# Graph network on one core: regrouped layer boundaries, last normalisation, gated unit and record batches

**Profile.** The page is one execution under the profiler, slowest core; times in us unless marked ns, Lnnn a source line. Parts: engine busy times, 40 slices in busy tenths (PEclk is TensorE's granted clock), DMA queues, the critical chain, the costliest instruction groups (busy, mean ns, idle before and its releaser), DMA issues. The chain is left out here.

```text
span 1319.9 us, 33529 instructions
## 1 busy us (share of the span) xinstructions
PE 1016.6 (77%) x9033; PEld 714.1 (54%) x9033; DVE 1107.4 (84%) x5312; ACT 836.7 (63%) x2640; POOL 862.7 (65%) x899
## 2 busy tenths in 40 slices
PE   1247675676678989899798889888887988988873
PEld 0101010011058889888576668666776866766752
DVE  8969997999976767666569988999989799899857
ACT  5648684767630000012379987989879799798743
POOL 1077777577777777576177777777777777777510
PEclk9855555656558989899569985999879599698755
DMA  9001000000010000012355554555555455555201
GB/s 321 1 22 23 18 22 18 18 18 22 17 28 19 23 19 19 17 45 73 111 152 154 149 144 130 154 143 148 145 141 149 132 151 149 137 154 145 68 0 25
DMA packets 98994, 113.01 MB, mean 86 GB/s; under 512 B 27873, under 2 KB 82940, under 8 KB 98812
## 3 DMA queue, kind: packets, MB, share of 16 engines
q0 software_dynamic: 35584, 56.95, 16.3%
q1 hardware_dynamic: 61436, 45.59, 13.0%
q10 hardware_dynamic: 1792, 8.36, 1.5%
HBM read 89.23 MB, written 21.58 MB: 84 GB/s over the span
## 5 line engine op out<-in xcount | busy, mean ns | idle before, releaser
L426 POOL DMA_INDIRECT edge_records<-record_ring,row_i x416 | 407.1, 979 | 209.8 <-issue 124.1
L1071 POOL DMA_INDIRECT row_ring<-target_rows,rec_ring x464 | 447.0, 963 | 143.0 <-issue 125.0
L361 PE MATMUL ps_counts<-dst_hot,src_hot 128*128 128x500 bf16 x416 | 192.1, 575 | 125.2 <-ACT src_hot L491 50.3
L361 PEld LDWEIGHTS ps_counts<-dst_hot,src_hot 128*128 128x128 bf16 x416 | 28.1, 105 | 288.7 <-ACT src_hot L491 214.2
L1166 ACT ACTIVATE by_src<-neg,score 128x128 f32<-128x128 bf16 x464 | 160.0, 393 | 27.2 <-DVE hidden_relu L1235 23.8
L1134 PE MATMUL ps_sum<-row_ring,edge_weight 128*128 128x65 f32 x928 | 170.5, 313 | 0.4
L1158 ACT ACTIVATE turn<-ps_turn 128x512 bf16<-128x512 bf16 x232 | 138.0, 595 | 44.9 <-PE ps_turn L1100 43.2
L1109 PE MATMUL ps_hid<-parts_of_pair,turn 128*128 128x145 bf16 x1392 | 165.1, 249 | 0.2
L745 DVE TENSOR_SCALAR dst_hot<-iota_cols,column_in_window 128x500 bf16<-128x500 f16 x416 | 149.5, 400 | 17.4 <-issue 17.4
L1152 ACT ACTIVATE edge_weight<-by_src,shift 128x128 f32<-128x128 f32 x464 | 157.6, 387 | 0.0
L1218 DVE TENSOR_TENSOR hidden_sum<-ps_hid,row_ring 128x290 f32<-128x290 f32 x232 | 105.3, 454 | 55.0 <-PE ps_hid L1111 36.8
(11 more groups left out here) (255 smaller groups left out, 2178.4 us busy)
## 6 DMA issues: line engine op xcount, KB each, us to landing
parts_of_pair<-source_rows SPq DMA_DIRECT2D x232, 108.8 KB
edge_records<-pad_records ACTq DMA_DIRECT2D x8, 986.0 KB, 12.4
rec_ring<-edge_records SPq DMA_DIRECT2D x58, 136.0 KB
row_ring<-target_rows,rec_ring POOLq DMA_INDIRECT x464
edge_records<-record_ring,row_i POOLq DMA_INDIRECT x416
attr_ring<-in_attr SPq DMA_DIRECT2D x26, 112.0 KB
source_rows<-adjacency SPq DMA_DIRECT2D x25, 108.8 KB
target_rows<-adjacency SPq DMA_DIRECT2D x25, 104.5 KB
```

The lines of the kernel that those rows point to most:

```text
L361: last = nc.tensor.matmul(ps_c[s][:], src_hot[:, s, j, :], dst_hot[:, s, j, :], start=(j == 0), stop=(j == 1))
L426: pool.indirect_dma_start(table[:, :], bass.IndirectOffsetOnAxis(ap=row_i[:, t:t + 1], axis=0), ring[:, j % SLOTS, k, :], None).then_inc(s ...
L1071: pool.indirect_dma_start(rows[:, t, :], None, qtable[:, :], bass.IndirectOffsetOnAxis(ap=rec[:, t, 0:1].bitcast(I32), axis=0)).then_inc(g ...
```

**Starting point.**

| what | before |
|---|---|
| median of 3 runs | 1323.38 us (1322.9 to 1323.86) |
| profiled execution, its own time | 1322.51 us |
| profiled execution, span | 1319.9 us |
| PE, DVE, ACT, POOL busy | 77%, 84%, 63%, 65% |
| granted TensorE clock, mean | 0.774 |
| first gather of the layers 1, 2, 3 starts, last gather ends | 392.0, 474.1, about 552, 628.4 us |
| scatter of records (POOL L426): first, last starts | 66.2, 621.0 us |
| first record read of the attention | 652.2 us |
| gated unit: first instruction, last of VectorE ends | 1267.1, 1316.9 us |

**Task.**

```python
h = relu(layernorm(x))
h = relu(gcn_conv(h, W0, b0)); h = relu(gcn_conv(h, W1, b1)); x = x + gcn_conv(h, W2, b2)
    # gcn_conv: D^-1/2 (A + I) D^-1/2 (h W) + b
h = relu(layernorm(x))
# attention over the edges, softmax grouped by source node, then a gated unit:
feat   = concat(h[src], edge_attr, h[dst])
scores = relu(feat @ W_att1.T + b) @ W_att2.T + b
msg    = segment_sum(softmax_by_src(scores) * (h @ W_lin.T + b)[dst], src)
gi, gh = h @ W_ih.T + b_ih, msg @ W_hh.T + b_hh
r, z   = sigmoid(gi_r + gh_r), sigmoid(gi_z + gh_z)
n      = tanh(gi_n + r * gh_n)
x      = x + where(has_edges, (1 - z) * n + z * msg, h)
```

**Change tried.** Five things are done. (1) In the counting stage a shared batch comes every 15 pairs and there are 14 of them; ScalarE signals the first part before it writes the copy of it, and its wait for VectorE's remainder stands one pair later. (2) ScalarE writes the first bfloat16 part of the first layer's input. (3) The first two output tiles of every layer are gathered together; in layers two and three from the 20 tiles that are ready while the layer ahead finishes, and from the last five at the end. (4) The second normalisation goes by pairs of tiles, and the tables follow 5 tiles behind. (5) The gated unit goes by groups of five tiles, unrolled; GpSimd does the last three operations of four of the five groups, and no longer the sum of x and h.

```diff
-    LAG = 8
+    PAIRS = [slice(a, min(a + 2, NB)) for a in range(0, NB, 2)]
+    LAG = 5
...
-    EARLY, FIRST = 2, 10
-    shared = range(EARLY, EARLY + len(range(FIRST, NP + 2, BATCH)))
+    EARLY, FIRST, EVERY = 2, 8, 15
+    BESIDE = (2, 10, 18), (2, 10, 18), (2, 8)
+    shared = range(EARLY, EARLY + len(range(FIRST, NP - 4, EVERY)))
...
-                    nc.scalar.activation(parts_in_ring(j)[:, :, 0, :], attr_in[:, j % ASLOTS, :, :], ACT.Copy)
-                    nc.scalar.activation(parts_in_ring(j)[:, :, 3, :], attr_in[:, j % ASLOTS, :, :], ACT.Copy).then_inc(first_part, 1)
-                j = shared_at(i, 3)
+                    nc.scalar.activation(parts_in_ring(j)[:, :, 0, :], attr_in[:, j % ASLOTS, :, :], ACT.Copy).then_inc(first_part, 1)
+                j = shared_at(i, 2)
+                if j is not None:
+                    nc.scalar.activation(parts_in_ring(j)[:, :, 3, :], attr_in[:, j % ASLOTS, :, :], ACT.Copy)
+                j = shared_at(i, 4)
                 if j is not None:
                     act.wait_ge(rest_ready, j - EARLY + 1)
...
+                if b % SC == SC - 1:
+                    act.wait_ge(h_made, b + 1)
+                    gs = slice(b + 1 - SC, b + 1)
+                    nc.scalar.activation(h3[0][:, gs, 0, :], h[:, gs, :], ACT.Copy).then_inc(h_high, 1)
...
+            for g in range(GROUPS):
+                pe.wait_ge(finished, (g + 1) * SC)
+                for m in range(2):
+                    gather(0, m, g * SC, (g + 1) * SC)
+            turn(0)
             for layer in range(3):
-                done, h_in = layer * NB, h3[layer % 2]
-                for m in range(NB + 2 if layer < 2 else NB + LAG + 1):
...
+                if layer < 2:
+                    after = done + NB
+                    pe.wait_ge(finished, after + NB - 5)
+                    bank_free(after)
+                    gather(layer + 1, 0, 0, 10)
+                    turn(after - 1)
+                    gather(layer + 1, 0, 10, NB - 5)
+                    multiply(after - 2)
+                    bank_free(after + 1)
+                    gather(layer + 1, 1, 0, 10)
+                    multiply(after - 1)
+                    gather(layer + 1, 1, 10, NB - 5)
+                    pe.wait_ge(finished, after + NB)
+                    for m in range(2):
+                        gather(layer + 1, m, NB - 5, NB)
+                    turn(after)
...
             for g in range(GROUPS):
-                v.wait_ge(h_made, (g + 1) * SC)
-                ch.link(nc.vector.tensor_copy(part[0], h[:, gs, :]))
+                v.wait_ge(h_high, g + 1)
...
-                if m >= SC + 1 and (m - SC - 1) % SC == 0 and (m - SC - 1) // SC < GROUPS:
-                    norm_begin((m - SC - 1) // SC)
+                for g, gs in enumerate(PAIRS):
+                    if m == gs.stop + 1:
+                        norm_begin(g)
+                    if m == gs.stop + 2:
+                        norm_end(g)
...
# gated unit
+        def rest(eng, ch, g, finished):
+            t = t1[:, of(g), :]
+            ch.link(eng.tensor_tensor(t, t, h[:, of(g), :], ALU.subtract))
+            ch.link(eng.tensor_tensor(t, t, has[:, of(g)].unsqueeze(2).to_broadcast([P, G, D]), ALU.mult))
+            eng.tensor_tensor(xh[:, of(g), :], xh[:, of(g), :], t, ALU.add).then_inc(finished, 1)
...
-            nc.gpsimd.tensor_tensor(xh[:], x[:], h[:], ALU.add).then_inc(added, 1)
+            for g in range(GROUPS - 1):
+                pool.wait_ge(blended, g + 1)
+                rest(nc.gpsimd, ch, g, finished)
...
+            ch.link(nc.vector.tensor_tensor(xh[:], x[:], h[:], ALU.add))
+            for g in range(GROUPS):
+                ps = ps_g[g % 2]
+                v.wait_ge(made, g + 1)
+                nc.vector.tensor_tensor(rz[:, of(g), :], gi[:, of(g), 0:2 * D], ps[:, 0:G, 0:2 * D], ALU.add).then_inc(summed, 1)
+                if g >= 1:
+                    finish(g - 1)
+                v.wait_ge(gated, g + 1)
+                t = t1[:, of(g), :]
+                ch.link(nc.vector.scalar_tensor_tensor(t, rz[:, of(g), 0:D], 1.0, ps[:, 0:G, 2 * D:3 * D], ALU.add, ALU.mult))
+                nc.vector.scalar_tensor_tensor(nn[:, of(g), :], t, 0.5, gi[:, of(g), 2 * D:3 * D], ALU.mult, ALU.add).then_inc(pre_n, 1)
+            finish(GROUPS - 1)
+            v.wait_ge(blended, GROUPS)
+            rest(nc.vector, ch, GROUPS - 1, last_finished)
```

More of the change, by code:

```diff
@@ L288, in front @@
     we_r, we_p = p_rest[:, 0, :], tmp2[:].rearrange("p s d -> p (s d)").bitcast(BF16)[:, 0:3 * HW].rearrange("p (k c) -> p k c", k=3)
-    assert AC % 2 == 0 and 3 * HW + 1 + 2 * QL <= (LAG + 1) * BN
+    assert AC % 2 == 0 and 3 * HW + 1 + 2 * QL <= (LAG + 2) * BN
     def parts_of(i):
@@ L344, in front @@
     assert E // PAIR == NP - 1
-    EARLY, FIRST = 2, 10
-    shared = range(EARLY, EARLY + len(range(FIRST, NP + 2, BATCH)))
+    EARLY, FIRST, EVERY = 2, 8, 15
+    BESIDE = (2, 10, 18), (2, 10, 18), (2, 8)
+    shared = range(EARLY, EARLY + len(range(FIRST, NP - 4, EVERY)))
     def shared_at(i, after):
         i -= FIRST + after
-        return EARLY + i // BATCH if i >= 0 and i % BATCH == 0 and EARLY + i // BATCH in shared else None
+        return EARLY + i // EVERY if i >= 0 and i % EVERY == 0 and EARLY + i // EVERY in shared else None
     def parts_in_ring(j):
@@ L527, in _ @@
                     keep_tables(m - LAG - 2)
-                if m >= SC + 1 and (m - SC - 1) % SC == 0 and (m - SC - 1) // SC < GROUPS:
-                    g = (m - SC - 1) // SC
-                    act.wait_ge(var2, g + 1)
-                    nc.scalar.activation(st2[:, g % 2, 2, :], st2[:, g % 2, 1, :], ACT.Sqrt).then_inc(std2, 1)
+                for g, gs in enumerate(PAIRS):
+                    if m == gs.stop + 1:
+                        n = gs.stop - gs.start
+                        act.wait_ge(var2, g + 1)
+                        nc.scalar.activation(st2[:, g % 2, 2, 0:n], st2[:, g % 2, 1, 0:n], ACT.Sqrt).then_inc(std2, 1)
         @block.tensor
@@ L604, in _ @@
             pe.wait_ge(wloaded, 16 * NW)
-            for layer in range(3):
-                done, h_in = layer * NB, h3[layer % 2]
-                for m in range(NB + 2 if layer < 2 else NB + LAG + 1):
[L608 to L629, removed]
@@ new lines, in gather, with bank_free @@
+            def gather(layer, m, first, end):
+                for b in range(first, end):
+                    last = nc.tensor.matmul(ps_agg[(layer * NB + m) % 2][:].rearrange("p (k d) -> p k d", k=3),
+                                            adj[:, b * AC + m * BN:b * AC + m * BN + P], h3[layer % 2][:, b, :, :],
+                                            start=(b == 0), stop=(b == NB - 1))
+                if end == NB:
+                    last.then_inc(gathered, 1)
+            def bank_free(n):
+                if n >= 2:
+                    pe.wait_ge(summed, n - 1)
@@ new lines, in turn, with multiply @@
+            def turn(n):
+                pe.wait_ge(summed, n + 1)
+                if n >= 1:
+                    pe.wait_ge(turned_c, n)
+                nc.tensor.transpose(ps_t[:], agg[:, n % 2, :], ident[:]).then_inc(turned, 1)
+            def multiply(n):
+                pe.wait_ge(turned_c, n + 1)
+                pe.wait_ge(finished, NB + n)
+                nc.tensor.matmul(ps_o[:], agg_t[:, n % 2, :], keep["wg"][:, n // NB, :], start=True, stop=True).then_inc(multiplied, 1)
+            for g in range(GROUPS):
+                pe.wait_ge(finished, (g + 1) * SC)
+                for m in range(2):
+                    gather(0, m, g * SC, (g + 1) * SC)
@@ L630, in _ @@
+            turn(0)
+            for layer in range(3):
+                done = layer * NB
+                for m in range(2, NB):
+                    bank_free(done + m)
+                    gather(layer, m, 0, NB)
+                    turn(done + m - 1)
+                    multiply(done + m - 2)
+                    if layer == 2 and LAG <= m:
                         node_turn(m - LAG)
@@ L632, in _ @@
                         node_tables(m - LAG - 1)
+                if layer < 2:
[14 more added lines that the diff above has]
+                    turn(after)
+            for m in range(NB, NB + LAG + 1):
+                if m == NB:
+                    turn(3 * NB - 1)
+                if m <= NB + 1:
+                    multiply(2 * NB + m - 2)
+                if m < NB + LAG:
+                    node_turn(m - LAG)
+                node_tables(m - LAG - 1)
         @block.vector
@@ L876, in norm_begin @@
             def norm_begin(g):
[L878 to L879 removed]
+                gs, s = PAIRS[g], st2[:, g % 2, :, 0:PAIRS[g].stop - PAIRS[g].start]
+                n = gs.stop - gs.start
+                v.wait_ge(finished, 3 * NB + gs.stop)
                 ch.link(nc.vector.tensor_reduce(s[:, 0, :], x_sb[:, gs, :], AX.X, ALU.add))
```

(126 more changed lines are left out.)

44 lines of the change are left out of this document (9 added, 35 removed).

**Effect.** New time over old: 0.9694, so faster.

The changed kernel takes 1282.17 us, median of four runs (1279.29 to 1284.99), beside 1323.14 us of the kernel before on the same chips: ratio 0.9694, 95% interval 0.9668 to 0.972. It is 41 us faster. The profiled execution took 1279.29 us with a span of 1277.3 us.

The account below looks back on a forecast made before the run. It took VectorE to bound the counting and TensorE the changed gated unit, with attention unchanged. Counting minus 10, first layer minus 4, boundaries minus 3, behind the last gather minus 5, gated unit minus 17: minus 39, 1284 us, range 1274 to 1298.

Parts of the forecast that it names:

- Counting, predicted minus 10: Counting stage: VectorE's eleven waits of about 1 us mostly go, 11 us; one more shared batch adds about 1 us.
- GpSimd, at about 20 us a batch, can just follow a batch every 15 pairs: Counting stage: GpSimd, needing about 20 us a batch, keeps up with the closer batches; no cost put on it.
- First layer, predicted minus 4: Start of layer one: one VectorE cast less in each of five groups, second tile's 25 matmuls hidden; 4 us less.
- Boundaries, predicted minus 3: Two layer boundaries: 2.6 us of gathers move into TensorE's idle 3.5 us, last tile's chain slightly delayed; 1.5 us less each.
- Behind the last gather, predicted minus 8 and 3 given back: After layer three's gathers: three tiles of tables fewer, short normalisation, 8 us less; small operations and earlier tables return 3.
- the short normalisation: Behind the last gather: a short normalisation remaining there, forecast with three tiles of tables fewer to save 8 us together.
- Gated unit, predicted minus 17: Gated unit: 53 us becomes 34 by operations on five tiles, TensorE then bounding; GpSimd may cost 2; 17 us less.
- The opening 3.5 us ... go: Start of the gated unit: the 3.5 us where VectorE's tiny operation lasts as long as GpSimd's sum disappear.
- The price for GpSimd's twelve operations: Gated unit: GpSimd's twelve operations may hold VectorE up for 2 us more.
- The strongest way to slower: Whole kernel: GpSimd lockout, third-layer VectorE limit and busy ring slot cancel all gains, 1328 us; chance of slower 0.015.
- the ring slot: Counting: a ring slot is not free, costing 0.5 us a batch and more; one condition for a slower kernel.
- VectorE as the limit of the third layer: Layer three: the thirteen normalisation groups make VectorE the limit, plus 10 us; one condition for a slower kernel.

**Why the prediction was right, and where its terms were off.**

The main cause of the 41 us is idle time taken away at four places. In the gated unit (17.3 us), at the starts of the three layers (11.2) and behind the last gather (4.5), TensorE waits less for VectorE's chains. In the counting VectorE's own 13 waits of 1 us went: 14.4 us, of which 5.5 came back as a new wait. Measured alone, the gated unit gave 17 us (1303.39 us), the new order at the layers' starts 14 (1308.06 us; 12 in its trace), the counting's whole change 8 (1313.3 us). With the 4.5 us they make 43 or 44, beside the 41 measured; the attention stayed at 611 us.

The prediction forecast 1284 us as a sum of five terms, minus 39; 1282.17 was measured. The mechanisms held, but that the sum came so close is in part luck: the waits that went in the counting gave 4 us more than forecast, the new wait behind it, put at nothing in the sum, took 5.5, and the boundaries gave 4 us more than forecast.

**Counting, predicted minus 10: net minus 8.9, from two larger pieces.** The mechanism was right. VectorE lost about 1 us at each shared batch (one that ScalarE and VectorE split together) since ScalarE, held at its wait for VectorE's remainder, was late with a one-hot matrix. With that wait one pair later and nothing else changed the counting ended 15.0 us earlier and the kernel took 1307.15 us. The gain was put too low, in part as the row read covered only 130 to 370 us: over the whole counting there were 13 waits, 13.0 us. The step that failed is "GpSimd, at about 20 us a batch, can just follow a batch every 15 pairs". It does not: it scatters 20.4 us at a batch, and without the waits VectorE's fifteen pairs and their batch take 19.2 us. At the old pace, 21.6 us for sixteen pairs, fifteen would have taken about 20.3 (an estimate from that pace); the step did not count what the change itself would speed up. GpSimd fell 1.3 us behind with each batch, and the second of two preparations right behind the counting found its slot still in use. VectorE waited 9.7 us there and the first layer began 5.5 us later. With the whole change of the counting and nothing else the kernel took 1313.3 us, 6 us more than with the later wait alone.

**First layer, predicted minus 4 (one cast less on VectorE, 25 gathers hidden): minus 4.4.** Right in mechanism and in total, not in its split. Up to the first sum, with the cast on ScalarE, it was 0.6 us less. Most of the rest is the second tile: its sum stood 4.0 us behind the first one before and 0.4 behind it now, so hiding it was worth 3.6 us and not its full-clock 2.6. TensorE was at 1.2 GHz there in the kernel before (granted clock 0.50 from 382 to 402 us).

**Boundaries, predicted minus 3: about minus 7.** The step that failed took the gathers of one tile at their full-clock 2.6 us less a delay of the last tile's chain. The delay was there, 1.3 us: the last tile is ready 6.6 us behind the 25th sum and not 5.3. But 40 of the 50 gathers of two tiles were moved, and what idleness costs was left out. Before, the 50 gathers behind the gap took 6.37 and 6.94 us instead of 4.5, since the granted clock had fallen to half. In the changed kernel TensorE gathers during the last tiles' chain and the clock over both boundaries is 1.00 instead of 0.75 and 0.76. With the new order alone the two boundaries and the layers behind them were 7.2 us shorter.

**Behind the last gather, predicted minus 8 and 3 given back: minus 4.5 and 0.9.** Three tiles of tables fewer did remain, 8 for 11, at about 1.8 us each in the kernel before: some 5 us (an estimate from that pace), which is the whole gain. The step that failed is the short normalisation: it gave nothing. VectorE now does two small ones of nine operations each between the tables of four tiles, where it did one of nine operations on five tiles, and TensorE waits for it 3.8 us, where it waited 3.0. With the normalisation back in groups of five and the tables 8 tiles behind (1288.0 us) the stretch took 24.0 us instead of 19.4, and layer three 0.9 us less, no more than its noise: the thirteen groups cost the layer less than the 3 us forecast. The sum, minus 5 forecast, came out at about minus 3.7.

**Gated unit, predicted minus 17: minus 17.3.** The total was right, its terms only in part. That blending could lie under TensorE's work was in it, without a price of its own: with the blending of all groups held behind the gates the kernel took 1285.7 us and the unit was 8.7 us longer. The loop of the gates gave 8.0: it takes 18.5 us for five groups and took 26.5 for 25 tiles. "The opening 3.5 us ... go" held for TensorE, which begins 1.1 us behind VectorE's first instruction instead of 6.4. VectorE's first gates came only 0.6 us sooner (7.7 us behind it instead of 8.3), as TensorE has to turn and multiply five tiles before them. TensorE's work then bounds the unit, as forecast: 23.1 us with its waits (forecast 22), with 1.1 ahead (2), 8.5 of chain behind it (7) and 2.7 of store (3), 35.4 us for the forecast 34 or, with GpSimd's price, 36. The price for GpSimd's twelve operations, forecast at 2 us, was at most 2.5: six operations of VectorE took 0.36 to 0.54 us longer beside them, two of them ahead of a wait for TensorE.

**The strongest way to slower** had three conditions. One came true and cost 5.5 us (the ring slot), one partly and for at most 2.5 us (GpSimd in VectorE's way), one hardly or not at all (VectorE as the limit of the third layer, 0.9 us). The other stretches together gained 48 us, far more than these took back.

**What to carry to other kernels.**

Where two engines build one thing together, look at how far each runs ahead: a wait placed one step too early in the order of the engine that runs ahead stalled the bound engine every time, and moving it by two indices alone gained 15 us. Before a ring is filled faster, take the filler's pace as it will be after the change, and count how far the reader will be behind at the point where the filling bunches: here 1.3 us a batch were enough to make a wait of 9.7 us. At a stage border count TensorE's gap twice, once as idle time and once as slower matmuls behind it, and fill it with that part of the next stage that is ready.

**What the runs showed of the hardware.**

An operation of VectorE that reads two operands from SBUF lasts up to twice as long while GpSimd works on SBUF: of the same shape, L1421 took 0.49 us alone and 0.85 or 0.86 beside GpSimd, L1401 0.49 and 1.03. One that reads one of its operands from PSUM did not suffer: L1415 took 0.81 or 0.82 us and L1420 0.48 or 0.49, beside GpSimd or alone. The timelines of both engines in the changed kernel:

```profile
1266.14 0.85 POOL L1337 TENSOR_TENSOR gru_t<-gru_t,has_edge 128x320 f32<-128x320 f32 x1
1267.07 1.20 POOL L1338 TENSOR_TENSOR x_plus_h<-x_plus_h,gru_t 128x320 f32<-128x320 f32 x1
```
```profile
1266.33 0.81 DVE L1415 TENSOR_TENSOR rz<-gates_in,ps_gates 128x640 f32<-128x640 f32 x1
1267.06 0.48 DVE L1400 TENSOR_TENSOR gru_t<-message,nn 128x320 f32<-128x320 f32 x1
1267.57 1.03 DVE L1401 SCALAR_TENSOR_TENSOR gru_t<-rz,gru_t 128x320 f32<-128x320 f32 x1
```

The Trainium skill (GPSIMD Engine Reference, Specifications) states that GpSimd shares its SBUF interfaces with VectorE and contends with those VectorE instructions that are in a two-port performance mode or have two SBUF inputs. For the two inputs the trace agrees, with 0.5 us on an operation of 0.49. It is not so for every overlap: L1400 also reads two SBUF operands and took its usual 0.48 us, while GpSimd's operation beside it took 1.20 us instead of 0.86, so either of the two may be the one that gives way. Nor are two inputs needed: in the kernel before, the comparison on 25 elements, which reads one operand from SBUF, lasted 3.45 us beside GpSimd's sum of 3.55; in the changed kernel, where GpSimd does nothing at that point, the same comparison (L1410) takes 0.17 us. No run shows in which mode VectorE does it.
